# ScalarE's queue instead of SyncE's begins the expert weight loads of the slots

### What does this kernel compute?

```python
xn = _layernorm(x)
out = x + attn(xn) + ffn(xn)

# ffn: L=4 layers, E=4 experts, H=128, F=512, K=2
def _moe_layer(x, rw, rb, g, b, w1, b1, w2, b2):
    probs = softmax(x @ rw + rb)
    vals, idx = top_k(probs, 2);  vals = vals / vals.sum(-1)
    xe = layernorm(x)[None] * g + b
    h  = gelu(xe @ w1 + b1)            # every expert
    y  = h @ w2 + b2
    return sum over the 2 chosen experts of vals * (x + y)
```

### What does the change do?

The fetch of expert and flag and the two weight loads go from SyncE's program to ScalarE's. SyncE fetches only the first row, and begins the loads of rows and the stores of results. ScalarE fetches four slots ahead instead of three, at the end of its step; it begins the `wb1` load of slot g+3 directly behind the gelu of g+1, and the `wb2` load of slot g+1 between the kept rows and its piece of the attention. The waits of the loads are the same. The wait for the packed weights at the start goes to ScalarE as well.

```diff
+        def read(engine, cells, top):
+            return nc.values_load_multi_w_load_instructions(
+                cells, engines=(engine,), min_val=0, max_val=top,
...
         # SyncE
-                (row,) = read(tab[p % 2][0:1, k, 0:1], ROWS - W)
-                e, fresh = read(tab[p % 2][0:1, k, 1:3], E - 1)
-                entries[s] = row, e, fresh
+                (entries[s],) = read(mybir.EngineType.SP, tab[p % 2][0:1, k, 0:1], ROWS - W)
...
-            for i in range(2):
-                sp.wait_ge(st_pk[i], 16 * ((L - 1) * E // 2))
-            sp.wait_ge(ld_pk2, 16 * (2 * (L - 1) * E + 1))
             for s in range(3):
                 fetch(s)
-            load_wb1(0)
-            load_wb2(0)
-            load_wb1(1)
             for p in range(NP):
                 g0 = p * NS
-                load_xs(g0)
-                load_xs(g0 + 1)
-                load_wb2(g0 + 1)
-                load_xs(g0 + 2)
-                load_wb1(g0 + 2)
+                for s in range(g0, g0 + 3):
+                    load_xs(s)
                 for k in range(NS):
...
                     if k > 0:
                         store_y(g - 1)
-                        if g + 1 < NP * NS:
-                            load_wb2(g + 1)
                     if k + 3 < NS:
                         load_xs(g + 3)
-                    if k + 1 < NS and g + 3 < NP * NS:
-                        load_wb1(g + 3)
...
         # ScalarE
+            def fetch(s):
+                p, k = divmod(s, NS)
+                if k == 0:
+                    act.wait_ge(dve_tab, p + 1)
+                entries[s] = read(mybir.EngineType.Activation, tab[p % 2][0:1, k, 1:3], E - 1)
+
+            def load_wb1(s):
+                p = s // NS
+                if s >= 2:
+                    act.wait_ge(act_gelu, 2 * s - 2)
+                e, fresh = entries[s]
+                act.dma_start(wb1[s % 2][:].bitcast(fp32),
+                              pk1_d[p // 2 * E:p // 2 * E + E][bass.ds(e, 1)].rearrange("o p f -> p (o f)"),
+                              cond=(fresh != 0)).then_inc(ld_wb1[s % 2], 16)
+
+            def load_wb2(s):
+                p = s // NS
+                if s >= 2:
+                    act.wait_ge(dve_ys, s - 1)
+                e, fresh = entries.pop(s)
+                act.dma_start(wb2[s % 2][:],
...
+            for i in range(2):
+                act.wait_ge(st_pk[i], 16 * ((L - 1) * E // 2))
+            act.wait_ge(ld_pk2, 16 * (2 * (L - 1) * E + 1))
+            for s in range(4):
+                fetch(s)
+            load_wb1(0)
+            load_wb2(0)
+            load_wb1(1)
+            load_wb2(1)
             for p in range(NP):
...
                 gelu(g0)
+                load_wb1(g0 + 2)
                 for k in range(NS):
...
                     if k + 1 < NS:
                         gelu(g + 1)
+                        if g + 3 < NP * NS:
+                            load_wb1(g + 3)
                     if k + 2 < NS:
                         act.wait_ge(pe_tx, g + 3)
                         ins = keep_hi(g + 2, 0)
...
                         ins.then_inc(act_tx, 1)
+                    if 1 < g + 1 < NP * NS:
+                        load_wb2(g + 1)
                     attend(g)
+                    if g + 4 < NP * NS:
+                        fetch(g + 4)
```

More of the change, by code:

```diff
@@ L423, in tile_of @@
             return (r % 2) * HT + t
+        def read(engine, cells, top):
+            return nc.values_load_multi_w_load_instructions(
+                cells, engines=(engine,), min_val=0, max_val=top,
+                skip_runtime_bounds_check_because="the counts of a half's tokens bound its table")[1]
         block = ctx.enter_context(nc.Block())
@@ L507, in load_xs @@
                     sp.wait_ge(pe_tx, s - 2)
-                row, e, fresh = entries[s]
+                row = entries[s]
                 sp.dma_start(xs[:, s % 3],
@@ L515, in store_y @@
                 sp.wait_ge(dve_ys, s + 1)
-                row, e, fresh = entries.pop(s)
+                row = entries.pop(s)
                 sp.dma_start(ys_d[p % 2][bass.ds(row, W), :].rearrange("(t p) h -> p t h", p=P),
@@ L616, in dense_step @@
                     weigh(n + 1)
+            entries = {}
+            def fetch(s):
[17 more added lines that the diff above has]
+                act.dma_start(wb2[s % 2][:],
+                              pk2_d[p // 2 * E:p // 2 * E + E][bass.ds(e, 1)].rearrange("o p f -> p (o f)"),
+                              cond=(fresh != 0)).then_inc(ld_wb2[s % 2], 16)
             def gelu(s):
```

### What did one profiled run look like?

One profiled execution on the slowest core, in us unless ns is written; L12 is line 12 of the kernel. 1 busy time (PEld: TensorE's weight loads), 2 busy tenths in 40 slices (PEclk: granted clock), 3 DMA queues, 4 the chain that ended last, 5 costly groups with the idle time before them and its releaser, 6 DMA issues.

```text
span 1061.3 us, 19404 instructions
## 1 busy us (share of the span) xinstructions
PE 855.5 (81%) x6119; PEld 781.6 (74%) x6119; DVE 684.9 (65%) x2676; ACT 438.1 (41%) x1086; POOL 435.1 (41%) x464
## 2 busy tenths in 40 slices
PE   5999998879849987698878888699886998789910
PEld 2869988769739886587867887688875887678910
DVE  7837897597634666666867866478675776545312
ACT  4434553332304652544533552445542535454500
POOL 4101011610500263563646556264663726473056
PEclk8999998999869999899998998799997999989965
DMA  9993100210235243352442453324634643457322
GB/s 291 415 364 84 41 18 23 80 40 2 80 120 152 71 142 100 116 160 77 130 136 75 143 184 98 115 85 153 185 105 123 189 127 91 132 170 235 87 60 74
DMA packets 117686, 134.52 MB, mean 127 GB/s; under 512 B 14560, under 2 KB 89424, under 8 KB 117584
## 3 DMA queue, kind: packets, MB, share of 16 engines
q1 hardware_dynamic: 104056, 107.01, 31.9%
q0 software_dynamic: 12288, 25.19, 7.7%
q10 hardware_dynamic: 1240, 1.08, 0.4%
HBM read 136.49 MB, written 58.74 MB: 184 GB/s over the span
## 4 chain that ended last, share of the span: by engine, by line
PE 62%; DVE 18%; issue 7%; DMA 5%; POOL 3%; ACT 2%; SPq 1%; DVEq 0%; POOLq 0%; ACTq 0%
PE bank L1734 17%; PE bank L1609 8%; PE bank L1719 5%; PE bank L1721 4%; PE bank L1720 4%; PE bank L1786 3%; PE bank L1700 2%; DMA xs<-xs_d 2%; PE bank L1598 2%; DMA w<-ys_d,idx 2%; PE bank L1599 2%; PE bank L1600 2%; DVE rem L935 2%; POOL xs_d L791 1%; PE bank L1615 1%
## 5 line engine op out<-in xcount | busy, mean ns | idle before, releaser
L625 ACT ACTIVATE hid<-bank,wb 128x256 f32<-128x256 f32 x456 | 180.5, 474 | 286.3 <-PE bank L1721 286.2
L783 POOL DMA_INDIRECT w<-ys_d,idx x192 | 185.3, 965 | 166.0 <-DMA ys_d<-ysb 110.3
L1734 PE MATMUL bank<-wb,hid 128*128 128x128 f32 x1824 | 232.7, 282 | 7.2 <-issue 7.2
L1734 PEld LDWEIGHTS bank<-wb,hid 128*128 128x128 f32 x1824 | 223.3, 198 | 18.1 <-issue 17.0
L791 POOL DMA_INDIRECT xs_d<-xh,idx x192 | 189.6, 987 | 111.2 <-issue 52.0
L1719 PE MATMUL bank<-xT_hi,wb 128*128 128x256 f32 x456 | 146.0, 320 | 42.7 <-issue 41.3
L1721 PE MATMUL bank<-xT_lo,wb 128*128 128x256 f32 x456 | 136.4, 299 | 0.0
L1720 PE MATMUL bank<-xT_hi,wb 128*128 128x256 f32 x456 | 136.3, 299 | 0.0
L607 ACT ACTIVATE hid<-bank,bias 128x512 f32<-128x512 f32 x128 | 85.0, 688 | 117.9 <-PE bank L1600 117.8
L1236 DVE TENSOR_TENSOR xT_lo<-bank,xT_hi 128x256 fp32r<-128x256 f32 x114 | 47.3, 419 | 132.5 <-ACT xT_hi L632 115.2
L1719 PEld LDWEIGHTS bank<-xT_hi,wb 128*128 128x128 f32 x456 | 94.3, 207 | 49.2 <-issue 47.7
(11 more groups left out here) (275 smaller groups left out, 1431.5 us busy)
## 6 DMA issues: line engine op xcount, KB each, us to landing
wb<-pk_d SPq DMA_DIRECT2D x114, 514.0 KB
wb<-pk_d SPq DMA_DIRECT2D x114, 320.0 KB
xs<-xs_d SPq DMA_DIRECT2D x114, 128.0 KB
ys_d<-ysb SPq DMA_DIRECT2D x114, 128.0 KB, 1.9
xs_d<-xs SPq DMA_DIRECT2D x2, 4608.0 KB, 27.4
ys_d<-xs SPq DMA_DIRECT2D x2, 4608.0 KB, 34.8
pk_d<-wb SPq DMA_DIRECT2D x12, 512.0 KB, 3.2
raw<-in_L_ffn_w SPq DMA_DIRECT2D x4, 1024.0 KB, 7.7
```

The costliest lines, as they stand in the source:

```text
L625: ins = A.activation(hid[s % 2][:, f, 0:W], bank[(2 * s + i) % NH_PS][:, (f % 2) * W:(f % 2 + 1) * W], ACT.Gelu, bias=wb1[s % 2][:, 2 * F ...
L783: G.indirect_dma_start(out=gy[:, t % RING, k], out_offset=None, in_=ys_d[r % 2][:, :], in_offset=bass.IndirectOffsetOnAxis(ap=idx[r % 2][: ...
L1734: ins = T.matmul(ys_ps[:, t * D:(t + 1) * D], hid[s % 2][:, f, t * P:(t + 1) * P], wb2[s % 2][:, f * D:(f + 1) * D], start=(f == 0), stop= ...
```

### What were the times without the change?

| | |
|---|---|
| median of 3 runs | 1065.82 us (1061.55 to 1067.06) |
| profiled execution | 1063.03 us, span 1061.3 us |
| TensorE busy | 855.5 us (81%) |
| VectorE busy | 684.9 us (65%) |
| ScalarE busy | 438.1 us (41%) |
| GpSimd busy | 435.1 us (41%) |
| chain that ended last | PE 62%, DVE 18%, issue 7%, DMA 5%, POOL 3%, ACT 2% |
| weight loads in the slots | 114 of 514 KB, 114 of 320 KB (if they move) |

### What did the forecast say?

TensorE was taken to set the slots' time, with ScalarE's order the path behind the exponentials. 27 us there, 3 to 5 us on the shortest steps and 3 to 5 us back at the start gave about +26 us: 1091 us, range 1068 to 1114.

### What happened to the run time?

The kernel now needs 2.6% more time.

With the change the kernel takes 1091.47 us (median, 1088.28 to 1094.24) against 1063.68 us before in the same comparison: the ratio is 1.0259, with a 95% interval of 1.0213 to 1.0305. The profiled execution took 1091.91 us, with a span of 1090.2 us.

The account below looks back on a forecast made before the run.

Parts of the forecast that it names:

- Direction and path: In the steady slots, work added to ScalarE's program order delays TensorE; slower by over 0.5% was given chance 0.81.
- the exponentials: Between the gelu ahead of a batch's exponentials and the high part behind them: 1.7 us unhidden, 16 batches, 27 us.
- the other steps: Elsewhere, 0.4 to 0.7 us of added load between gelu and high part, mostly hidden; 3 to 5 us on shortest steps.
- the start: At the kernel's beginning, SyncE's row loads no longer stand behind three weight loads; maybe 3 to 5 us back, once.
- VectorE's wait of 0.68 us: Behind a batch's exponentials, VectorE was said to wait 0.68 us for ScalarE's high part before keeping the low part.
- The way to the other side: ScalarE's register work runs ahead, most loads cost nothing, the start's gain remains: about 1058 us; faster by over 0.5%: 0.09.

### Why was the prediction right in its sum and wrong in its terms?

- **Main cause.** The load of the first weights was put between ScalarE's gelu and its copy of the high part of the next rows. VectorE's low part and then TensorE's hidden matmuls wait for that copy. With this load alone on ScalarE the kernel took 1093.42 us; with both weight loads of the steady slots back on SyncE it took 1057.19 us. These 36.2 us are the loss, and the changed start gives 8.0 us of it back; the whole change took 1091.47 us against 1063.68 us before. It is the place that counts, not ScalarE or its queue: with both loads on ScalarE, but behind the copy, the kernel took 1068.31 us.
- **Direction and path: right.** It was forecast that ScalarE's order is the path behind a batch's exponentials, that SyncE held nothing up in the steady slots, and that the work added to that order makes the kernel slower. It took 1091.47 us where 1091 us was forecast. The closeness is in part luck, since three terms of the sum were off and cancelled: the exponentials cost less, the other steps more, and the start gave back more than forecast. (The terms as stated add up to 27 us in the middle, not 26.)
- **Term missed: the exponentials.** The forecast was 1.7 us for each of 16 batches, 27 us. In the traces before and after, the sixteen slot steps that hold the wait behind the exponentials (from one slot's hidden matmuls to the next one's) took 12.8 us longer in all, 0.80 us a batch. One error was to price four pieces, two first-weight loads, a second-weight load and a fetch, as if all held ScalarE. The second weights' load and the fetch run while the engine still works on instructions handed to it; with those two on ScalarE and the first weights on SyncE the kernel took 1058.11 us, within the noise of the 1057.19 us with neither. What holds ScalarE up is the load that waits for ScalarE's own last result: the copy then starts 0.50 us behind the gelu if the load moves nothing and 0.76 us if it moves its weights (594.38 to 595.14 us in one slot), where it had started 0.12 us before the gelu's recorded end. Two such loads a batch would make 1.24 us or more (2 x 0.62), so a part of this was hidden too; where is not shown.
- **A loose reading.** VectorE's wait of 0.68 us was put down to the high part. The row names the copy that ScalarE makes right behind it (`rT`): in such a slot the program gives VectorE its signal behind that second copy. The path is the same.
- **How the hold comes about.** The load's register instructions carry its wait. The first of them starts 0.03 us behind the gelu, then come some 0.3 us of register work and 0.09 us (nothing moves) or 0.36 us (it moves) of issue, and about 0.1 us later the copy. The Trainium skill, on the page "Perfetto Trace Analysis", section "DMA Instruction — HWDGE (DVE, Sync)", has the sequencer hold at a transfer until its semaphores are met and its descriptors made, and only then free for the next instruction. The trace agrees that the copy starts only behind the end of the issue (595.04 us and 595.14 us in the slot above).
- **Term missed: the other steps.** They were put at 3 to 5 us, because attention matmuls and VectorE's queue would hide the delay. Added up over the traces before and after, they lost about 23 us (36.2 less 12.8). Some 9 us of this are idle time of TensorE; over all steps it stood idle ahead of the hidden matmuls 42 times instead of 28. The other 14 us are slower matmuls, the next point.
- **Step left out: the clock.** The forecast had no term for it. Where TensorE's idle stretch behind one batch's exponentials grew from 1.74 to 3.13 us, the granted clock of the next 3.4 us was 0.51 instead of 1.00, the lower level of 1.2 GHz. Over the slots the time at that level rose from 94.8 to 122.3 us, and the same 4442 matmuls were busy 609.86 us instead of 593.57 us: 16.3 of the 36.2 us. The runs agree with the traces: averaged over an execution the granted clock was 0.897 to 0.904 in the four runs with only the first weights on ScalarE, and 0.912 to 0.916 in the four with both weights back on SyncE. The Trainium skill, on the page "TensorE: Matmul & The Clock Gate", section "Part 1: The HAM clock gate (the "warmup" mystery)", states it the same way round: "the default state is throttled, and activity releases the throttle." The trace agrees with the 0.51 behind the idle stretch.
- **Term mis-sized: the start.** It was put at 3 to 5 us. Once the row loads no longer stood behind three weight loads (begun at 304.12, 305.21 and 305.93 us), the first hidden matmul of the slots came 7.4 us earlier, and with that part of the change alone the kernel took 1057.19 us against 1065.23 us, 8.0 us less.
- **The way to the other side.** The strongest rival was that ScalarE's register work runs ahead and costs nothing, at about 1058 us. That holds for the second weights and the fetch (1058.11 us). It fails for the first weights because of where their wait stands: with that load behind the copies instead of ahead of them, the kernel took 1068.31 us, and with the second weights' load ahead of it in turn, 1060.59 us.
- **A smaller cause.** With the first weights' load begun just ahead of the second's on the same queue, TensorE waited 8.6 us, 11 times, for second weights that were late; the swap took these waits away and the time fell by 7.7 us. In the changed kernel the same line reads 7.9 us, but putting the second weights back on SyncE there gained nothing (1093.42 us): the late second weights are gone, and the waits ahead of the hidden matmuls read 54.1 us instead of 51.3 us. How much of it counts while the first weights' load stands in front was not separated further.

### What carries over to other kernels?

In this kernel a transfer begun from ScalarE cost next to nothing where it waited for nothing that ScalarE had just been given (1058.11 against 1057.19 us): it went out while the handed-over instructions still ran. A transfer that waited for ScalarE's own last result held up the copy behind it, for the wait and the register work too, even when it moved nothing (0.62 us a slot; 0.88 us when it moved). So put such a transfer behind the instruction that another engine is waiting for, and the transfer that is needed first ahead of the one that is needed later (1060.59 against 1068.31 us). When a step with TensorE on the path gets a longer idle stretch, look at the granted clock of the stretch behind it as well as at the idle time.

### What was not expected of the hardware?

- A conditional load that moves nothing still costs ScalarE 0.09 us of issue and some 0.3 us of register work; in 114 slots 46 loads of each kind moved data.
- Idle time and slow matmuls came in parts of like size: with the first weights alone moved to ScalarE, about 20 us of idle time and about 15 us of matmuls at the lower clock (132.4 against 101.5 us at that level).
- ScalarE's wait for its own gelu without any load behind it moved the copy by 0.15 us a slot and the kernel by about 5 us (1063.05 against 1058.11 us), with intervals of the two ratios that just touch (0.9965 to 1.0009 and 0.9924 to 0.9965). The trace points elsewhere than to the copy: TensorE's waits for late second weights rose from 0.5 to 9.8 us, as their load, which stands behind that wait, was now begun together with the first weights'. No run separates the two.
